# A fused gated-scan and FFN layer on eight cores: 1024 prefix tokens instead of 256, and projections with tokens on partitions

**Trace summary.** How to read it: one execution, slowest core, us unless ns; L and a number is a source line. 1 busy time by engine, 2 the same in 40 slices (tenths; PEclk the granted TensorE clock), 3 DMA queues, 4 the chain that set the end, 5 groups by cost and what they waited for, 6 DMA issues and landing times.

```text
span 2341.2 us, 27185 instructions; the slowest of 8 cores (2335.5 to 2341.2 us)
## 1 busy us (share of the span) xinstructions
PE 2154.7 (92%) x10528; PEld 1034.2 (44%) x10528; DVE 621.0 (27%) x1413; ACT 301.7 (13%) x564; POOL 336.3 (14%) x550
## 2 busy tenths in 40 slices
PE   2667999999999895999999999999999999999993
PEld 2444444444444453444444444444444444444441
DVE  2431000002333223333332322222232333323322
ACT  2421111111000114010101000000101010011001
POOL 1111000000001000111111111111111112111120
PEclk9899999999999997899999999999999999999997
DMA  6998444444446641344444444443444444444642
GB/s 98 170 169 144 81 72 81 72 81 73 72 79 97 113 70 39 107 149 157 151 152 149 153 149 149 149 148 128 151 153 153 153 153 153 153 144 153 213 147 99
DMA packets 81197, 297.13 MB, mean 127 GB/s; under 512 B 9904, under 2 KB 10032, under 8 KB 80048
## 3 DMA queue, kind: packets, MB, share of 16 engines
q0 software_dynamic: 78624, 286.30, 47.6%
q1 hardware_dynamic: 2448, 9.10, 1.1%
HBM read 271.25 MB, written 8.39 MB: 119 GB/s over the span
## 4 chain that ended last, share of the span: by engine, by line
PE 86%; DMA 9%; ACT 2%; issue 2%; DVE 1%; SPq 0%; POOL 0%; DVEq 0%; POOLq 0%; ACTq 0%
PE psA L317 65%; PE psA L406 19%; DMA wb<-wf 2%; DMA wb<-wz 2%; DMA wb<-wzg 1%; PE psT L367 1%; DMA maskv_sb<-maskv 1%; ACT fbuf L478 1%; DMA ytm<-x_own 1%; DMA wb<-wo 1%; DMA out<-xstage 1%; DMA wb<-wgu 0%; ACT xn_fm L513 0%; DMA wb<-wdn 0%; DVE wb L699 0%
## 5 line engine op out<-in xcount | busy, mean ns | idle before, releaser
L317 PE MATMUL psA<-xn_fm,wb 128*128 128x512 bf16 (+1 forms) x4864 | 991.5, 367 | 68.5 <-DMA wb<-wf 28.0
L317 PEld LDWEIGHTS psA<-xn_fm,wb 128*128 128x128 bf16 x4864 | 478.9, 99 | 579.7 <-issue 87.1
L317 PE MATMUL psA<-xlnfm,wb 128*128 128x512 bf16 x2560 | 554.3, 380 | 2.7 <-DVE xlnfm L567 2.7
L699 DVE TENSOR_SCALAR wb<-wb 128x2048 bf16<-128x2048 bf16 x384 | 267.9, 700 | 637.5 <-DMA wb<-wgu 319.6
L317 PEld LDWEIGHTS psA<-xlnfm,wb 128*128 128x128 bf16 x2560 | 250.8, 98 | 305.9 <-issue 5.0
L254 POOL DMA_DIRECT2D wb<-wgu x256 | 165.1, 645 | 791.4 <-PE psA L317 762.5
L406 PE MATMUL psA<-fbuf,wb 128*128 128x512 bf16 x1024 | 226.2, 379 | 3.4 <-DVE wb L699 3.4
L406 PE MATMUL psA<-zbuf,wb 128*128 128x512 bf16 x1024 | 226.2, 379 | 0.0
L497 ACT ACTIVATE gasil<-psA,gscv 128x512 bf16<-128x512 f32 x128 | 88.0, 687 | 795.3 <-PE psA L317 795.3
L406 PEld LDWEIGHTS psA<-zbuf,wb 128*128 128x128 bf16 x1024 | 100.2, 98 | 120.8
L406 PEld LDWEIGHTS psA<-fbuf,wb 128*128 128x128 bf16 x1024 | 100.0, 98 | 118.4 <-issue 4.3
(11 more groups left out here) (77 smaller groups left out, 563.7 us busy)
## 6 DMA issues: line engine op xcount, KB each, us to landing
wb<-wgu POOLq DMA_DIRECT2D x256, 512.0 KB, 3.5
wb<-wdn POOLq DMA_DIRECT2D x128, 512.0 KB, 3.6
wb<-wf POOLq DMA_DIRECT2D x32, 512.0 KB, 9.2
wb<-wzg POOLq DMA_DIRECT2D x32, 512.0 KB, 7.8
wb<-wz POOLq DMA_DIRECT2D x32, 512.0 KB, 8.7
ytm<-x_own POOLq DMA_DIRECT2D x16, 512.0 KB, 13.7
wb<-wga POOLq DMA_DIRECT2D x16, 512.0 KB, 5.7
wb<-wgb POOLq DMA_DIRECT2D x16, 512.0 KB, 5.9
```

The costliest lines, as they stand in the source:

```text
L317: ins = t.matmul(psA[:, g % 4, 0:n], wb[w % 4][:, k, :], src[:, k, sl], start=(k == 0), stop=(k == 15))
L699: v.tensor_scalar(wb[w % 4][:], wb[w % 4][:], -128.0, None, ALU.add).then_inc(s_off, 1)
```

**Starting point.**

| | before |
|---|---|
| time, median of 3 (us) | 2342.97 (2341.74 to 2344.02) |
| the profiled execution: time / span of its slowest core (us) | 2342.8 / 2341.2 |
| PE busy | 2154.7 us, 92% |
| VectorE busy | 621.0 us, 27% |
| ScalarE busy | 301.7 us, 13% |
| mean granted TensorE clock, by core | 0.974 to 0.977 |
| PE idle ahead of the first transpose (DVE xntm) | 34.9 us |
| PE idle for DMA of wf, wz, wzg | 28.0, 14.7, 14.7 us |
| PE idle ahead of the LayerNorm's transposes (DVE ytm) | 22.9 us |
| DMA share, GB/s from 0 to 90 us | 0.76, 122 |
| DMA share, GB/s from 90 to 330 us | 0.76, 127 |

**Computes.**

```python
# x: (4, 2048, 2048); all projections 2048 x 2048; FFN width 8192
xn = rmsnorm(x) * rms_w
out_gate = silu(xn @ Wga.T) * (xn @ Wgb.T)
f = sigmoid(xn @ Wf.T + Wf_b)
z = (xn @ Wz.T) * sigmoid(xn @ Wzg.T)
h[t] = f[t] * h[t-1] + z[t]              # per channel, over the 2048 tokens
y = (out_gate * h) @ Wout.T + Wout_b + x
x = layernorm(x + y)
g = x @ dequant(gate_w).T                # dequant: (uint8 - 128) * scale of its row
u = x @ dequant(up_w).T
ffn = (silu(g) * u) @ dequant(down_w).T
out = layernorm(x + ffn)
```

**Modification.** The prefix is 1024 tokens, eight tiles; the first-half cores get zeros there, and the mask is gone. Each prefix weight block serves two halves of 512 tokens. The f, z, ga and gb stages of the own tokens are merged into one loop over channel blocks, five weight blocks each. Output and down projections take the activations as the stationary operand and 512 columns of weights as the moving one, so tokens are on the output's partitions and no float32 transposes remain. The output projection's weights (8 MB as bf16) are held in SBUF whole. LayerNorm statistics are taken by tile with bn_stats and bn_aggr. Down goes by 4 groups of 512 columns, with its weights in pairs of blocks, each pair used by four token tiles. psA has six banks (was four), tiles of x are loaded as float32, and the residual of the FFN and the output are held as float32 (yb). The core of the diff (lines taken out only where the counterpart is shown):

```diff
-PRE = 256
-NPT = PRE // 128
+NB = 6
+NW = 4
...
+    d_x = dram("x_own", [NT, D], F32)
+    d_xp = dram("x_pre", [NT, D], F32)
...
+    d_wo = dram("wo", [KS, 128, D], F32)
+    d_gu = dram("wgu", [KI, 2, 128, 16, 128], U8)
+    d_dn = dram("wdn", [4, 16, 128, 16, 128], U8)
...
+    xs = [at(f"xs{j}", [128, D], F32, E + 8 * j * K) for j in range(4)]
+    wo_hi = at("wo_hi", [128, 8, D], BF16, E)
+    hh_hi = at("hh_hi", [128, 32, 512], BF16, E)
+    wb = [at(f"wb{j}", [128, 16, 128], BF16, W + 4 * j * K) for j in range(NW)]
+    wd = [b[:].rearrange("p a c -> p (a c)") for b in wb]
+    bc = at("bc", [128, D], F32, G)
+    ut = [at(f"ut{j}", [128, D], F32, F + 8 * j * K) for j in range(2)]
...
+    psA = nc.alloc_psum_tensor("psA", [128, NB, 512], F32)
+    psB = nc.alloc_psum_tensor("psB", [128, 2, 8, 128], BF16)
...
+            sy.dma_start(out=idb[:], in_=d_idb).then_inc(s_c, 16)
+            for r in range(N_RMS):
+                if r >= 4:
+                    sy.wait_ge(s_xn, r - 3)
+                src = d_xp if r < NTT else d_x
+                tt = r % NTT
+                sy.dma_start(out=xs[r % 4][:], in_=src[tt * 128:(tt + 1) * 128, :]).then_inc(s_xs[r % 4], 16)
+                if r == 0:
+                    sy.dma_start(out=bc[:], in_=d_rms.broadcast_to([128, D])).then_inc(s_bc, 16)
+                if r == 3:
+                    for dst, src in ((fbv, d_fb), (gscv, d_gsc), (uscv, d_usc)):
+                        sy.dma_start(out=dst[:], in_=src).then_inc(s_c, 16)
+            sy.wait_ge(s_xn, N_RMS)
+            sy.dma_start(out=bc[:], in_=d_ob.broadcast_to([128, D])).then_inc(s_bc, 16)
             for tt in range(NTT):
+                if tt >= 2:
+                    sy.wait_ge(s_ln, tt - 1)
+                sy.dma_start(out=ut[tt % 2][:], in_=d_x[tt * 128:(tt + 1) * 128, :]).then_inc(s_u[tt % 2], 16)
+            sy.wait_ge(s_r2, NTT)
+            sy.dma_start(out=bc[:], in_=d_dsc.broadcast_to([128, D])).then_inc(s_bc, 16)
+            for tt in range(NTT):
+                sy.wait_ge(s_o, tt + 1)
+                sy.dma_start(out=d_out[tt * 128:(tt + 1) * 128, :], in_=yb[:, tt % 4, :]).then_inc(s_st, 16)
             sy.wait_ge(s_st, 16 * NTT)
...
+            def slot_read(w):
+                p = w - NW
+                if p < 0:
+                    return
+                if p < W_OWN:
+                    ks, m = divmod(p, 3)
+                    g.wait_ge(s_mm, g_pre(ks, 1, m) + 1)
+                elif p < W_FFN:
+                    ks, m = divmod(p - W_OWN, 5)
+                    g.wait_ge(s_mm, g_own(ks, m, 1) + 1)
+                else:
+                    tc, r = divmod(p - W_FFN, FFN_BLOCKS)
+                    if r < 2 * KI:
+                        g.wait_ge(s_mm, g_gu(tc, 0, 0) + r + 1)
+                    else:
+                        dg, p2 = divmod((r - 2 * KI) // 2, 8)
+                        if p2 < 7:
+                            g.wait_ge(s_pair, (tc * 4 + dg) * 7 + p2 + 1)
+                        else:
+                            g.wait_ge(s_mm, g_dn(tc, dg, 3) + 1)
             for ks in range(KS):
+                for m in range(3):
+                    slot_read(w_pre(ks, m))
+                    load(w_pre(ks, m), d_w[m][ks])
             for ks in range(KS):
+                for m in range(5):
+                    slot_read(w_own(ks, m))
+                    load(w_own(ks, m), d_w[m][ks])
+                if ks == 0:
+                    g.wait_ge(s_mm, G_OWN)
+                    g.wait_ge(s_xn, N_RMS)
+                g.dma_start(out=wo_k(ks), in_=d_wo[ks]).then_inc(s_wo, 16)
             for tc in range(2):
                 for ic in range(KI):
+                    for s in range(2):
+                        slot_read(w_gu(tc, ic, s))
+                        load(w_gu(tc, ic, s), d_gu[ic, s])
+                for dg in range(4):
+                    for b in range(16):
+                        slot_read(w_dn(tc, dg, b))
+                        load(w_dn(tc, dg, b), d_dn[dg, b])
...
+            def bank_free(g):
+                p = g - NB
+                if p >= 0:
+                    if vector_evacuates(p):
+                        t.wait_ge(s_vo, DVE_OUT[p])
                     else:
+                        t.wait_ge(s_ao, ACT_OUT[p])
+            def project(g, w, src, h):
+                bank_free(g)
                 for k in range(16):
+                    ins = t.matmul(psA[:, g % NB, :], wb[w % NW][:, k, :], src[:, k, h * 512:(h + 1) * 512],
                                    start=(k == 0), stop=(k == 15))
                 ins.then_inc(s_mm, 1)
+            def transposes(n, src):
                 for hb in range(2):
+                    if n >= 1:
+                        t.wait_ge(s_th if hb else s_tl, n)
                     for j in range(8):
                         dc = hb * 8 + j
                         ins = t.transpose(psB[:, hb, j, :], src[:, dc * 128:(dc + 1) * 128], idb[:])
+                    ins.then_inc(s_tr, 1)
...
+            t.wait_ge(s_c, 64)
+            for r in range(4):
                 rms_tr(r)
             for ks in range(KS):
+                for h in range(2):
+                    if ks == 0:
+                        tiles_in(4 * (h + 1))
+                    for m in range(3):
+                        w = w_pre(ks, m)
+                        if h == 0:
+                            t.wait_ge(*landed(w))
+                        project(g_pre(ks, h, m), w, xp_fm, h)
+                        if ks == 0 and h == 0:
+                            rms_tr(4 + m)
+                    if ks == 0 and h == 0:
+                        rms_tr(7)
+                if 2 <= ks < 2 + NTT:
+                    rms_tr(NTT + ks - 2)
+            tiles_in(N_RMS)
             for ks in range(KS):
+                for m in range(5):
+                    w = w_own(ks, m)
+                    t.wait_ge(*landed(w))
+                    for h in range(2):
+                        project(g_own(ks, m, h), w, xn_fm, h)
...
+            def ln_tr(tt):
+                t.wait_ge(s_ln, tt + 1)
+                transposes(N_RMS + tt, xln_tm[:, tt, :])
+            t.wait_ge(s_wo, 16 * KS)
+            t.wait_ge(s_gt, 2 * KS)
+            for tt in range(NTT):
+                for dc in range(4):
+                    g = g_out(tt, dc)
+                    bank_free(g)
+                    for k in range(KS):
+                        ins = t.matmul(psA[:, g % NB, :], hg[:, k, tt * 128:(tt + 1) * 128],
+                                       wo_k(k)[:, dc * 512:(dc + 1) * 512], start=(k == 0), stop=(k == KS - 1))
+                    ins.then_inc(s_mm, 1)
+                    if dc == 2 and tt >= 1:
+                        ln_tr(tt - 1)
             for tc in range(2):
+                tiles_in(N_RMS + 4 * (tc + 1))
+                off = tc * FFN_BLOCKS
                 for ic in range(KI):
                     for s in range(2):
+                        t.wait_ge(s_of, off + 2 * ic + s + 1)
+                        project(g_gu(tc, ic, s), w_gu(tc, ic, s), xln_fm, tc)
+                    if tc == 0 and ic == 1:
+                        ln_tr(NTT - 1)
                 t.wait_ge(s_vo, DVE_OUT[g_gu(tc, KI - 1, 1)])
+                for dg in range(4):
+                    for p in range(8):
+                        t.wait_ge(s_of, off + 2 * KI + dg * 16 + 2 * p + 2)
+                        for j in range(4):
+                            g = g_dn(tc, dg, j)
+                            if p == 0:
+                                bank_free(g)
+                            for i in range(8):
+                                k = p * 8 + i
+                                w = w_dn(tc, dg, 2 * p + i // 4)
+                                ins = t.matmul(psA[:, g % NB, :], hview(k)[:, j * 128:(j + 1) * 128],
+                                               wd[w % NW][:, (i % 4) * 512:(i % 4 + 1) * 512], start=(k == 0), stop=(k == KI - 1))
+                            if p == 7:
+                                ins.then_inc(s_mm, 1)
+                            elif j == 3:
+                                ins.then_inc(s_pair, 1)
...
+            def rms_stat(r):
+                ph = r % 2
+                a.wait_ge(s_xs[r % 4], 16 * (r // 4 + 1))
                 if r >= 2:
+                    a.wait_ge(s_vs, 5 * (r - 2) + 1)
+                a.activation(sqj[:], xs[r % 4][:], AF.Square, accum_out=ssq[:, ph:ph + 1]).then_inc(s_sq, 1)
+                a.wait_ge(s_vs, 5 * r + 1)
+                a.activation(rst[:, ph, 1:2], rst[:, ph, 0:1], AF.Sqrt).then_inc(s_rt, 1)
+            def upper(n):
+                if n < N_RMS:
+                    dst, tt = (xp_fm, n) if n < NTT else (xn_fm, n - NTT)
+                else:
+                    dst, tt = xln_fm, n - N_RMS
+                a.wait_ge(s_tr, 2 * n + 2)
+                a.activation(dst[:, 8:16, tt * 128:(tt + 1) * 128], psB[:, 1, :, :], AF.Copy).then_inc(s_th, 1)
...
+            for r in range(NTT):
```

(285 more changed lines are left out.)

612 lines of the change are left out of this document (109 added, 503 removed).

**After the run.** The edit cost 5.4% of the run time.

The changed kernel takes 2469.98 us (median of four executions) against 2342.6 us of before (the median with a fourth execution of 2342.24 us): a ratio of 1.0541, 95% interval 1.052 to 1.0561. It is slower by 5.4%. The profiled execution's slowest core spans 2466.9 us (before 2341.2 us).

The account below looks back on a forecast made before the run. The prediction took TensorE to bound the kernel: 2329 us of matmuls + 45 head + 30 transposes + 24 tail + 10 small waits = 2438 us, range 2412 to 2475 us.

Parts of the forecast that it names:

- 10,752 matmuls: Whole kernel: all matmuls of 512 columns on TensorE, at 216.6 ns each, were to take 2329 us.
- strongest way to end not slower: Whole kernel: 213.3 ns a matmul, 2294 us, with head, transposes and tail overlapped to 45 us, giving 2339 us; very unlikely.
- the head: Kernel start: 45 us, as eight float32 tiles instead of two must be normalised, four before the first group.
- The transposes of 16 tiles: Remaining tiles turned by TensorE: 1.86 us for the 16 transposes of one tile, 30 us.
- The tail: Kernel end: 24 us with norms by tile, where the kernel before took 39 us.
- Small waits: Around the matmuls: 10 us allowed.
- The risk that the prediction named: Down projection: two transfers and two subtractions must fit in one pair's 6.9 us; each us missed costs 64 us in all.
- Given back: Savings: output projection with LayerNorm about 128 us instead of 184; down projection 7 us in each of two halves.
- the 48 prefix blocks: Prefix of the kernel before: weight blocks come every 3.6 us, TensorE waits for each, with 1.92 us of work a block.

**Why the prediction was right, and which terms were off.**

The prediction was 2438 us, slower by 4%, with a range of 2412 to 2475 us; measured were 2469.98 us, near its upper end. The direction and the cause were right, the sum was 32 us short. That it came so close is in part luck: two terms were 54 us too low together, and two others 25 us too high. With those two right, the same sum would have been 2413 us, 57 us short.

The main cause: 1024 prefix tokens are four times the matmul columns of 256, and they turn a prefix that was limited by its weight transfers into one limited by TensorE. The first own group starts at 420.7 us instead of 215.7 us, 205 us later, and that is more than the whole loss of 126 us. TensorE's waits for weights in the prefix fell from 57 us to 4.2 us. With the prefix alone cut back to 256 tokens the new kernel took about 2265 us, 0.9651 of the kernel before, and its prefix ended at 216.4 us; with 512 tokens it took 2294.25 us.

Point by point, on the profiled execution (span 2466.9 us):

- The prediction took 10,752 matmuls at 216.6 ns, 2329 us. A pair of weight blocks of the down projection (32 matmuls) starts every 6.905 us, 215.8 ns a matmul: 10,752 x 215.8 ns = 2320 us, 9 us less. The 216.6 ns were an average over a stretch of the kernel before that began at a lower clock (granted 0.61 from 215.7 to 220 us, 13 matmuls in 4.3 us). As its strongest way to end not slower the prediction named 213.3 ns a matmul, with the rest around the matmuls down to 45 us; the 215.8 ns and the head below close it.
- The Trainium skill, "TensorE: Matmul & The Clock Gate", section "Wait — 56ns, not 53.3ns?", gives for back-to-back matmuls the columns over 2.4 GHz plus about 2.5 ns, 215.7 ns for 512 columns. The trace agrees, with 215.8 ns at a granted clock of 1.00.
- The head was the term that was mis-sized: the prediction gave 45 us to all that is no projection until the eight prefix tiles are in. The second half of the first block starts at 83.1 us after three groups (10.4 us), so the head cost 72.7 us, 28 us more. TensorE did nothing until 36.4 us, as it waited on one semaphore for three small constants queued behind four 1 MB tiles and 1 MB of norm weights, although the first normalised tile was ready at 18.5 us. With that wait confined to the identity matrix the second half began at 74.1 us. So about 9 of the 28 us were this wait, of which some 4 us were left at the end of the prefix; the kernel took 2462.98 and 2465.01 us. The rest was not tested alone; the trace shows it as a serial round over ScalarE, VectorE and TensorE of 4.9 us a tile (transposes at 46.16 and 51.02 us), and as a first group of 6.27 us instead of 3.45. The first ten matmuls of that group took 4.43 us, about twice the later pitch, though the granted clock reads 1.00 there; it reads 0.50 from 80 to 87 us, after TensorE had waited 5.49 us.
- The transposes of 16 tiles in the running stages were put at 30 us, by a piece of 1.86 us that stands in the LayerNorm gap of the kernel before. It was read at the wrong clock: in that gap the granted clock was 0.62 (940 to 948 us), while in the running stages, at 1.00, a tile's 16 transposes take 0.89 to 0.90 us (as at 295.65 us), 14.3 us for 16 tiles. The kernel before had it already: in its prefix, at 211.96 us, 16 such transposes took 1.06 us with the last one counted to its end. This term was 16 us too high. The tail was put at 24 us; from 2443.1 us, the end of the last matmul, to 2466.9 us it is 23.8.
- Small waits were put at 10 us. What is left of the span is 2466.9 - 2320.3 - 72.7 - 14.3 - 23.8 = 35.8 us, 26 us more. The trace names a releaser for 24.9 us of it: the down projection's waits for VectorE's subtraction (14.7 us) and for the last of the hidden activations (2.6 us), the prefix's for wz (4.2 us), and 3.4 us at the starts of the output and FFN stages. By stages, the two down projections hold 19.6 of the 35.8 us and the prefix 9.4. Of the remaining 11 us, 7.8 are matmuls that ran slower right behind a wait: the pieces that start at 83.07, 280.05, 1658.71 and 2392.96 us are 1.6 to 2.8 us longer than their counts at 215.8 ns, and the granted clock in their first 3 to 7 us was 0.54 to 0.59. About another 2.6 us are the way waits are counted, 16 times from the end of a matmul of 379 ns and not from its pitch of 216 ns.
- So two terms were too low, the head by 28 us and the small waits by 26, and two too high, the matmuls by 9 and the transposes by 16; the difference is 29 us in the span, and the median of the times lies 3 us above the span of the profiled execution.
- The risk that the prediction named, that two transfers and two subtractions do not fit into one pair's 6.9 us, hardly came true inside a group of columns: pairs follow at 6.9 us, with two waits in all, of 0.32 and 0.91 us. What the prediction had not seen stands at the boundary of the groups of 512 columns: VectorE evacuates four tiles there, about 2.2 us each, ahead of the next pair's subtraction, and TensorE waits 1.87 to 2.52 us, six times. With the subtraction moved ahead of the fourth evacuation TensorE's waits for subtractions in the down projections fell from 14.7 to 2.6 us and the kernel to 1.0465 of the time before.
- Given back: for the output stage the prediction expected 128 us in place of 184. It took 116.8 us in place of 169.2 from its first group to the FFN (the 184 began 15 us ahead of the first group, with the transfer of its first weights; TensorE waited for 9.2 us of them). For the down projections it expected 7 us each. The first took 230.2 us from its first matmul to the next stage's, against 231.5 us before, since the boundary waits replaced the float32 transposes; the second took 231.2 us from its first matmul to its last, against 227.3 us. So 1 us came back in place of 7 in the first, and none in the second; the last stage is shorter by its tail alone, 23.8 us for 38.7.
- In the kernel before, the prediction had TensorE wait for each of the 48 prefix blocks. The trace has 37 waits for them, 57 us; the pace of 3.6 us a block is right.

**What to carry to other kernels.**

Set the matmul time of a weight block beside its transfer time before adding tokens to a stage: added columns are cheap while the transfer is longer (here up to about 512 tokens, 3.45 us of matmuls a block: from 256 to 512 tokens the prefix stage itself grew by 11 us, and its head by 13), and cost their full matmul time beyond. Count the head as well, for each tile that must be ready before the stage can run. Do not let the first instruction of an engine wait on one semaphore that also counts small late loads; here that was 5 to 6 us of the time. Where an in-order engine both drains results and prepares the next operands, put the preparation among the drains, ahead of the last one, and count what the round takes at each boundary of the loops.

**What the runs showed of the hardware.**

Read by the page alone the changed kernel looks better, PE busy 96% instead of 92%, and it is 5.4% slower. The Trainium skill, "Perfetto Trace Analysis", section "Identifying the Most-Contended Engine", calls matmul busy time a poor measure of the distance to the roofline. Its reason, that pipelined matmuls look smaller in a trace, is tested by no run here; here the share misleads for another reason, as it counts the added prefix matmuls like all others.

A float32 tile of 1 MB took 16.4 us (median) from issue to landing for the eight prefix tiles, half of them issued at the start beside the weights, and 7.0 us for the own tiles later. In the first 36.4 us the DMA share was 0.93 at 230 GB/s, and three constants of 8 to 32 KB behind the tiles landed 28.5 to 29.4 us after they were issued: a small transfer at the end of a full queue took as long as the queue.

A wait of TensorE could cost more than its length. Behind one of 2.32 us in the down projection the next 96 matmuls took 22.57 us instead of 20.88, and the granted clock was 0.54 over the first 3.3 us, near the lower of its two levels (0.50, which is 1.2 GHz). Behind another wait of 2.37 us, at 1718 us, it stayed at 1.00. With the waits at the boundaries gone, the clock was 1.00 over both down projections.
